# Waits carried by the operation itself on four engines of a fused attention and feed-forward kernel

**Trace summary.** How to read it: one execution, slowest core, us unless ns; L and a number is a source line. 1 busy time by engine, 2 the same in 40 slices (tenths; PEclk the granted TensorE clock), 3 DMA queues, 4 the chain that set the end, 5 groups by cost and what they waited for, 6 DMA issues and landing times.

```text
span 910.4 us, 14881 instructions; the slowest of 8 cores (902.9 to 910.4 us)
## 1 busy us (share of the span) xinstructions
PE 761.3 (84%) x4852; PEld 424.7 (47%) x4852; DVE 676.7 (74%) x977; ACT 409.7 (45%) x660; POOL 81.6 (9%) x129
## 2 busy tenths in 40 slices
PE   0287868469786979668687999999999999999998
PEld 0132323123333323222374768567585775847645
DVE  1457668858888877789889699979689595995751
ACT  1577977346856567566353425134060331604200
POOL 3121110001000011001100001000000000001010
PEclk9998999566675598889898999999999999999999
DMA  8999798999438687777795033323041231313031
GB/s 195 233 234 247 153 236 183 221 218 217 115 132 190 198 284 224 228 247 252 202 256 184 24 47 63 55 36 82 2 69 48 47 70 16 56 24 47 1 82 58
DMA packets 60459, 124.69 MB, mean 137 GB/s; under 512 B 22488, under 2 KB 29024, under 8 KB 56288
## 3 DMA queue, kind: packets, MB, share of 16 engines
q0 software_dynamic: 22384, 54.80, 30.4%
q1 hardware_dynamic: 38000, 68.94, 25.2%
HBM read 112.45 MB, written 25.17 MB: 151 GB/s over the span
## 4 chain that ended last, share of the span: by engine, by line
PE 54%; DMA 14%; DVE 13%; issue 9%; ACT 5%; SPq 3%; POOL 1%; DVEq 1%; ACTq 0%; POOLq 0%
PE psY L885 11%; PE psX L885 11%; PE psOT L866 11%; PE psV L866 5%; PE psS L866 5%; DMA xs<-xoth 3%; DMA gat<-gat 3%; DMA WA<-wv_in 3%; SPq L430 2%; DMA wst<-wfc_in 2%; PE psOT L762 2%; PE psY L697 2%; DVE wfcT L1059 2%; DMA wpT<-wpq_scr 1%; DVE nmf L1098 1%
## 5 line engine op out<-in xcount | busy, mean ns | idle before, releaser
L885 PE MATMUL psX<-wpT,hq 128*128 128x512 bf16 x448 | 134.4, 381 | 5.5 <-DVE hq L1233 3.6
L885 PE MATMUL psY<-wpT,hq 128*128 128x512 bf16 x448 | 134.2, 381 | 0.0
L1491 ACT ACTIVATE h<-psV,bfc 128x256 f32<-128x256 f32 x64 | 30.3, 474 | 193.7 <-PE psV L866 193.7
L1202 DVE TENSOR_REDUCE hpart<-h 128x256 f32<-128x1024 f32 x56 | 107.9, 1927 | 7.7 <-ACT h L1491 7.7
L866 PE MATMUL psOT<-xqT,wfcT 128*128 128x256 bf16 x896 | 107.1, 273 | 0.1
L866 PEld LDWEIGHTS psOT<-xqT,wfcT 128*128 128x128 bf16 x896 | 87.6, 98 | 10.5 <-issue 0.4
L697 PE MATMUL psY<-lnT,WA 128*128 128x512 bf16 x256 | 63.6, 400 | 22.6 <-ACT lnT L1353 17.2
L1231 DVE TENSOR_TENSOR hq<-h,hM 128x1024 bf16<-128x1024 f32 x64 | 78.1, 1220 | 1.8 <-DVE hM L1213 1.8
L866 PE MATMUL psV<-xqT,wfcT 128*128 128x256 bf16 x512 | 67.2, 275 | 7.3 <-DMA xqT<-xq1a 6.0
L885 PEld LDWEIGHTS psX<-wpT,hq 128*128 128x128 bf16 x448 | 44.1, 98 | 58.0 <-issue 7.4
L1491 ACT ACTIVATE h<-psOT,bfc 128x256 f32<-128x256 f32 x112 | 52.9, 473 | 37.2 <-PE psOT L866 37.1
(11 more groups left out here) (166 smaller groups left out, 1244.8 us busy)
## 6 DMA issues: line engine op xcount, KB each, us to landing
wst<-wfc_in SPq DMA_DIRECT2D x16, 1024.0 KB, 7.1
wst<-wpj_in SPq DMA_DIRECT2D x16, 1024.0 KB, 9.8
xs<-xoth POOLq DMA_DIRECT2D x24, 512.0 KB, 10.9
xr<-xown POOLq DMA_DIRECT2D x16, 512.0 KB, 8.7
wpq_scr<-uq SPq DMA_DIRECT2D x16, 512.0 KB, 7.5
xt<-y SPq DMA_DIRECT2D x16, 512.0 KB, 4.1
wpT<-wpq_scr SPq DMA_DIRECT2D x16, 512.0 KB, 8.7
y<-ob POOLq DMA_DIRECT2D x28, 256.0 KB, 4.8
```

The lines of the kernel that those rows point to most:

```text
L885: return E.matmul(ps.rearrange("p (c n) -> p c n", n=64), hq[(8 * g + e // 4) % 12][:, e % 4, 128 * u:128 * u + 128], wpT[:, 8 * hf:8 * hf ...
L1202: E.tensor_reduce(out=dst, in_=h[:, 4 * c:4 * c + 4, :].rearrange("p e t -> p t e"), axis=AXX, op=ALU.max, apply_absolute_value=True).then ...
L1491: E.activation(out=h[:, e, :], in_=fbank[b][:, 0:256], func=ACT.Gelu, bias=bfc[:, e:e + 1]).then_inc(s_gelu, 1)
```

**Old kernel.**

| what | value |
|---|---|
| measured time, median of 3 | 911.73 us (907.98 to 922.56) |
| profiled execution | 911.96 us, span of its slowest core 910.4 us |
| TensorE busy | 761.3 us (84%) |
| VectorE busy | 676.7 us (74%), 977 instructions |
| ScalarE busy | 409.7 us (45%), 660 instructions |
| GpSimd busy | 81.6 us (9%) |
| chain that ended last, by share | TensorE 54%, DMA 14%, VectorE 13%, issue 9%, ScalarE 5%, DMA queue 3% |

**Task.**

```python
# attention: every token looks at the 128 means of 64 tokens that end at or before it
a = layernorm(x)
summary = windowed_mean(a, 64)                       # [2, 128, 1024]
q, k, v = a @ Wq + bq, summary @ Wk + bk, summary @ Wv + bv      # 16 heads of 64
x = x + (softmax(mask(q k^T / 8)) v) @ Wo + bo
# feed-forward, block floating point: blocks of 32 along K share an exponent, 3 mantissa bits
h = block_quant(layernorm(x)) @ block_quant(w_fc).T + b_fc       # 4096 hidden
x = x + block_quant(gelu(h)) @ block_quant(w_proj).T + b_proj
```

**Change tried.** On VectorE, ScalarE, GpSimd and the DMA queue (SyncE), one `E.wait_ge(s, n)` ahead of an operation is removed, and the operation gets `._wait_ge(s, n)` with the same semaphore and value. Where an operation has more than one wait, the others stay in front as instructions. TensorE's program is not touched, and neither is any operation, tile, transfer or order. The pattern, from each engine:

```diff
# DMA queue
-                        E.wait_ge(s_round, round_done(n))
-                        E.dma_start(out=wpq_blocks[i], in_=uq[i % 2]).then_inc(s_uq[i % 2], 16)
+                        E.dma_start(out=wpq_blocks[i], in_=uq[i % 2])._wait_ge(s_round, round_done(n)).then_inc(s_uq[i % 2], 16)
...
# GpSimd
-                    E.wait_ge(s_xsum, t + 1)
-                    E.dma_start(out=y_out[128 * t:128 * t + 128, :], in_=xa_buf[t % 4]).then_inc(s_xm[t % 4], 16)
+                    E.dma_start(out=y_out[128 * t:128 * t + 128, :], in_=xa_buf[t % 4])._wait_ge(s_xsum, t + 1).then_inc(s_xm[t % 4], 16)
...
# VectorE: statistics (one of two waits), variance (one of three), maxima, rounding
-                    E.wait_ge(s_stats, stats_done(k, 0) - 1)
                     if k >= 2:
                         E.wait_ge(s_rstd, 2 * k - 2)
-                    E.bn_aggr(out=mva[kk][:, 0, :], in_=bnh).then_inc(s_stats, 1)
+                    E.bn_aggr(out=mva[kk][:, 0, :], in_=bnh)._wait_ge(s_stats, stats_done(k, 0) - 1).then_inc(s_stats, 1)
...
                     E.wait_ge(s_var, 2 * k + 1)
-                    E.wait_ge(s_sums, 2 * k + 2)
                     if k >= 2:
                         E.wait_ge(s_rstd, 2 * k - 2)
...
-                        E.wait_ge(s_max, MAX0[n] + 1)
-                        halve(u3, 512).then_inc(s_max, 1)
+                        halve(u3, 512)._wait_ge(s_max, MAX0[n] + 1).then_inc(s_max, 1)
...
-                        E.wait_ge(s_round, ROUND0[n] + 1)
-                        top(gat[g].rearrange("p c n -> p (c n)"), 256).then_inc(s_round, 1)
+                        top(gat[g].rearrange("p c n -> p (c n)"), 256)._wait_ge(s_round, ROUND0[n] + 1).then_inc(s_round, 1)
...
-                    E.wait_ge(s_round, add_done(n))
-                    E.tensor_tensor(out=u4, in0=u4, in1=mb, op=ALU.subtract).then_inc(s_round, 1)
+                    E.tensor_tensor(out=u4, in0=u4, in1=mb, op=ALU.subtract)._wait_ge(s_round, add_done(n)).then_inc(s_round, 1)
...
# ScalarE
-                    E.wait_ge(s_rden, 2 * n + 1)
-                    E.activation(out=rTs[k], in_=rTs[k], func=ACT.Exp, scale=-1.0).then_inc(s_rden, 1)
+                    E.activation(out=rTs[k], in_=rTs[k], func=ACT.Exp, scale=-1.0)._wait_ge(s_rden, 2 * n + 1).then_inc(s_rden, 1)
```

More of the change, by code:

```diff
@@ L451, in load_x2 @@
                     E.wait_ge(s_sums, 2 * NSTEP)
-                E.dma_start(out=xt, in_=y_out[128 * t:128 * t + 128, :]).then_inc(s_xt, 16)
+                E.dma_start(out=xt, in_=y_out[128 * t:128 * t + 128, :])._wait_ge(s_xm[t % 4], 16 * (t // 4 + 1)).then_inc(s_xt, 16)
             def turn_x2(g, u):
-                E.wait_ge(s_x2q, 5 * (2 * g + u) + 5)
                 if g == 0:
@@ L462, in turn_x2 @@
                 E.dma_start_transpose(out=xqTs[x2_key(g)][:, :, 128 * u:128 * u + 128],
-                                      in_=xq_at(g, u)).then_inc(s_xq[u], 16)
+                                      in_=xq_at(g, u))._wait_ge(s_x2q, 5 * (2 * g + u) + 5).then_inc(s_xq[u], 16)
             def norm2():
@@ L485, in sync_program @@
                     E.wait_ge(s_sq, 16)
-                E.wait_ge(s_gelu, e + 1)
-                E.dma_start(out=wpT[:, c].rearrange("p e n -> p (e n)"), in_=wpq_blocks[c]).then_inc(s_wp[c // 4], 16)
+                E.dma_start(out=wpT[:, c].rearrange("p e n -> p (e n)"), in_=wpq_blocks[c])._wait_ge(s_gelu, e + 1).then_inc(s_wp[c // 4], 16)
                 if e == 1:
@@ L511, in sync_program @@
                 col = 512 * (a % 2) + lo
-                E.wait_ge(s_fin, n + 1)
                 E.dma_start(out=y_out[128 * (14 + a // 2):128 * (15 + a // 2), col:col + w],
-                            in_=ob[a][:, lo:lo + w]).then_inc(s_ye[a], 16)
+                            in_=ob[a][:, lo:lo + w])._wait_ge(s_fin, n + 1).then_inc(s_ye[a], 16)
             for k in range(4):
@@ L565, in value_weights @@
                     if n == 31:
-                        E.wait_ge(s_query, 32)
-                        E.dma_start(out=WA, in_=wv_in.rearrange("(j p) n -> p j n", p=128)).then_inc(s_WA, 16)
+                        E.dma_start(out=WA, in_=wv_in.rearrange("(j p) n -> p j n", p=128))._wait_ge(s_query, 32).then_inc(s_WA, 16)
                     yield
@@ L583, in prep @@
                     if s == NSLOT - 1:
-                        E.wait_ge(s_key, NSLOT)
-                        E.dma_start(out=WB, in_=wo_in.rearrange("(j p) n -> p j n", p=128)).then_inc(s_WB, 16)
+                        E.dma_start(out=WB, in_=wo_in.rearrange("(j p) n -> p j n", p=128))._wait_ge(s_key, NSLOT).then_inc(s_WB, 16)
                     yield
@@ L596, in prep @@
                     if s == NSLOT - 1:
-                        E.wait_ge(s_value, NSLOT)
-                        E.dma_start(out=brow, in_=bo_in).then_inc(s_brow, 16)
+                        E.dma_start(out=brow, in_=bo_in)._wait_ge(s_value, NSLOT).then_inc(s_brow, 16)
                         load_xa(2)
@@ L634, in gpsimd_program @@
                         "q": value_weights(), "k": prep(), "x": scores(), "p": project(), "z": next_xa()})
-            E.wait_ge(s_proj, 16)
-            E.dma_start(out=bpb, in_=bpj_in.broadcast_to([128, D])).then_inc(s_brow, 16)
+            E.dma_start(out=bpb, in_=bpj_in.broadcast_to([128, D]))._wait_ge(s_proj, 16).then_inc(s_brow, 16)
             for n in range(4 * (NGRP - 1)):
@@ L640, in gpsimd_program @@
                 t, k = 2 * g + a // 2, out_buffer(g, a)
-                E.wait_ge(s_res, n + 1)
                 E.dma_start(out=y_out[128 * t:128 * t + 128, 512 * (a % 2):512 * (a % 2) + 512], in_=ob[k],
-                            accum_op=ALU.add).then_inc(s_y[k], 16)
+                            accum_op=ALU.add)._wait_ge(s_res, n + 1).then_inc(s_y[k], 16)
         def tensor_program(E):
@@ L956, in variance @@
                     a = acs[k % 2]
[L957 removed]
                     E.scalar_tensor_tensor(out=a[:, 2:3], in0=a[:, 0:1], scalar=-1.0 / D ** 2, in1=a[:, 0:1],
[L959 removed]
+                                           op0=ALU.mult, op1=ALU.mult)._wait_ge(s_sums, 2 * k + 1).then_inc(s_var, 1)
                     E.wait_ge(s_var, 2 * k + 1)
[L961 removed]
                     if k >= 2:
@@ L964, in variance @@
                     E.scalar_tensor_tensor(out=mva[k % 2][:, 1, 1:2], in0=a[:, 1:2], scalar=1.0 / D, in1=a[:, 2:3],
-                                           op0=ALU.mult, op1=ALU.add).then_inc(s_var, 1)
+                                           op0=ALU.mult, op1=ALU.add)._wait_ge(s_sums, 2 * k + 2).then_inc(s_var, 1)
                     yield
@@ L1009, in maxima @@
                         halve(u3, 1024).then_inc(s_max, 1)
-                        E.wait_ge(s_max, MAX0[n] + 1)
-                        halve(u3, 512).then_inc(s_max, 1)
+                        halve(u3, 512)._wait_ge(s_max, MAX0[n] + 1).then_inc(s_max, 1)
                         yield
[L1013 to L1018, removed]
+                        halve(u3, 256)._wait_ge(s_max, MAX0[n] + 2).then_inc(s_max, 1)
+                        halve(u3, 128)._wait_ge(s_max, MAX0[n] + 3).then_inc(s_max, 1)
+                        top(u, 64)._wait_ge(s_max, MAX0[n] + 4).then_inc(s_max, 1)
                         yield
@@ L1022, in maxima @@
                     halve(u3, 512).then_inc(s_max, 1)
-                    E.wait_ge(s_max, MAX0[n] + 1)
-                    halve(u3, 256).then_inc(s_max, 1)
+                    halve(u3, 256)._wait_ge(s_max, MAX0[n] + 1).then_inc(s_max, 1)
                     yield
                     g = gat_of(i)
-                    E.wait_ge(s_max, MAX0[n] + 2)
                     if i in (7, 8):
@@ L1032, in maxima @@
                     E.tensor_tensor(out=gat[g][:, 3, :].rearrange("p (g c) -> p g c", g=2), in0=u3[:, :, 0:128],
-                                    in1=u3[:, :, 128:256], op=ALU.max).then_inc(s_max, 1)
+                                    in1=u3[:, :, 128:256], op=ALU.max)._wait_ge(s_max, MAX0[n] + 2).then_inc(s_max, 1)
                     yield
@@ L1069, in prep @@
                     n = 8 if s < 2 else 4
-                    E.wait_ge(s_add, 6 * s + 6)
-                    E.tensor_reduce(out=smn[R, 0:1], in_=psX[R, :], axis=AXX, op=ALU.add).then_inc(s_smn, 1)
-                    E.wait_ge(s_smn, 2 * s + 1)
+                    E.tensor_reduce(out=smn[R, 0:1], in_=psX[R, :], axis=AXX, op=ALU.add)._wait_ge(s_add, 6 * s + 6).then_inc(s_smn, 1)
                     E.tensor_scalar(out=smn[R, 1:2], in0=smn[R, 0:1], scalar1=-1.0 / D, scalar2=None,
-                                    op0=ALU.mult).then_inc(s_smn, 1)
+                                    op0=ALU.mult)._wait_ge(s_smn, 2 * s + 1).then_inc(s_smn, 1)
                     yield
@@ L1081, in prep @@
                     E.tensor_copy(out=summT[:, :, R], in_=psO_b16[:, 0:256].rearrange("p (j c) -> p j c", c=32)
-                                  ).then_inc(s_summT, 1)
```

(96 more changed lines are left out.)

30 lines of the change are left out of this document (6 added, 24 removed).

**After the run.** Run time went down by 1.4%.

The kernel after the change takes 897.48 us (median of 4 runs, 895.71 to 898.01). The ratio to the kernel before is 0.9861, 95% interval 0.9819 to 0.9902: 1.4% faster, which is 12.7 us of 911.0 us (the median of before in the later rounds). Ratios leave out the executions in which some cores showed a lower granted clock and which took longer, while a median counts them. The mean span of the 8 cores in the profiled executions went from 905.8 to 892.4 us.

What follows compares the result with a forecast made beforehand. In the first 500 us no engine is full and work passes between engines; afterwards TensorE bounds. VectorE's 13 us and ScalarE's 3 us, counted half, give 8 us of 911.7: 903.5 us, range 893 to 910.

Steps and rivals of the forecast that it cites:

- The second part gives nothing.: From about 500 us on the change has nothing to take hold of; TensorE is busy throughout 600 to 700 us.
- A semaphore instruction is worth about 0.065 us on an exposed pair: Between dependent VectorE operations: gap 0.11 us with one wait in front, 0.17 with two, 0.24 with three; about 0.065 each.
- VectorE saves 13 us between dependent operations (200 of 280), ScalarE 3 us.: First 500 us: some 200 VectorE operations x 0.065 = 13 us; 60 ScalarE logarithm and exponential pairs, about 3 us.
- Half of it arrives.: Of what VectorE and ScalarE save in the first 500 us, half was counted: 8 us of 911.7.
- DMA arrivals, TensorE's stretches and waits that remain in front take no part.: In the first 500 us these were taken to gain nothing, so only half the saving was counted.
- Most of the issue share in the chain that ended last is longer pieces, which stay.: Between 226 and 262 us issue has 31.9% of the chain, mostly longer pieces with the engine working off other instructions.
- The way to slower: an operation that carries its wait can no longer begin before its forerunner's end.: On VectorE, 0.08 us lost on 200 operations of the path would be 16 us, so 928 us; slower given 0.03.

**Why the prediction was right in direction and range, and where it was short.**

The main cause: on VectorE a wait that stands as an instruction of its own holds up the operation behind it by 0.07 us, wherever that operation could otherwise start, and the change takes 753 of 1220 such instructions away, 495 of them ahead of the first 660 operations, which end at 500 to 515 us. With VectorE's waits for itself alone carried by the operations the kernel was 7.0 us faster than the 911.0 us of before, with VectorE's waits for other engines and DMAs alone 3.7 us, with those of ScalarE, GpSimd and the DMA queue alone 1.5 us. Together that is 12.2 us, of the 12.7 us that the whole change gives (0.0139 x 911.0); the intervals reach about 3, 2 and 1.5 us to each side, and 4 us for the whole change. The mean span of the 8 cores in the same runs gives 7.5, 3.7 and 1.0 us, and 12.8 us for the whole change. With the whole change made and VectorE's waits for itself put back in front as instructions, while the operations went on carrying them, only 4.6 us were left.

TensorE's clock brought at most a small part of the gain. The granted clock of the profiled executions went from 0.9005 to 0.9058 (mean of the 8 cores), but up to VectorE's operation 640 TensorE's matmuls were busy for 346.5 us before and 344.2 us after, so shorter matmuls account for some 2 us at most.

Idle time of VectorE over its first 660 operations, mean of the 8 cores in us; overlaps are starts before the forerunner's end:

| kernel | under 0.3 us | 0.3 us and over | overlaps | all |
|---|---|---|---|---|
| before | 34.0 | 98.1 | -25.1 | 107.0 |
| full change | 14.9 | 107.1 | -27.0 | 95.0 |
| VectorE's waits for itself alone carried | 16.3 | 110.5 | -25.9 | 100.9 |
| VectorE's waits for others alone carried | 33.3 | 94.4 | -26.6 | 101.1 |
| ScalarE, GpSimd and DMA queue alone | 34.1 | 97.1 | -25.4 | 105.8 |
| full change, VectorE's waits for itself also in front | 33.4 | 95.3 | -26.6 | 102.1 |

Point by point:

- *The second part gives nothing.* Right: VectorE's operation 750 starts 13.9 us earlier and its last 13.4 us earlier. TensorE is busy for all 100 us between 600 and 700 us in both kernels.
- *A semaphore instruction is worth about 0.065 us on an exposed pair (an operation right behind the one it depends on).* Right: the gap of a pair on the tile gat fell from 0.11 to 0.04 us, and rose again to 0.10 us when the instruction was put back in front of an operation that carries the same wait.
- *VectorE saves 13 us between dependent operations (200 of 280), ScalarE 3 us.* Too low by about a quarter. With VectorE's waits for itself alone carried, its idle times under 0.3 us fell by 17.7 us (34.0 to 16.3), which at 0.07 us is about 250 pairs; ScalarE's fell by 4.2 us (7.9 to 3.7) with ScalarE, GpSimd and the DMA queue alone changed. The total of 280 was right (283 such instructions went from the first part), but not its item of 64 for the statistics: 40 aggregates carry a wait for VectorE itself, and the 24 variance operations carry one for ScalarE.
- *Half of it arrives.* Less: of those 17.7 us, 7.0 reached the end (40%). The rest came back as longer waits of VectorE for others: idle times of 0.3 us and over rose from 98.1 to 110.5 us. The terms that the sum counted, 8 us in all, were measured at 7.0 + 1.5 = 8.5 us. That agreement is partly luck: the saving was put too low and the share that arrives, for which no reason was given, too high.
- *DMA arrivals, TensorE's stretches and waits that remain in front take no part.* This is the step that failed. An arrival is no earlier by itself, but VectorE used to pass a semaphore instruction after it: the maximum into nmf started 92.5 ns after TensorE's release and starts 23 ns after it, the product into qT 94 and 23 ns after ScalarE's. With only these waits carried the kernel gained 3.7 us (interval 1.9 to 5.6): a term that the sum left out, and most of the distance between the forecast gain of 8 us and the measured 12.7. Operations that keep a wait in front took part as well: in a sum on VectorE that follows TensorE, has two waits and keeps the late one in front, 162 ns became 93.
- *Most of the issue share in the chain that ended last is longer pieces, which stay.* They did not stay. Issue in the chain went from 81.4 to 46.3 us (mean of the 8 cores), its pieces of 0.3 us and over from 48.3 to 28.7 us and the shorter ones from 33.0 to 17.6 us. That is 35 us less issue for a gain of some 13 us, so part of the time is now put down to other entries of the chain, and the share of issue is no measure of what the wait instructions cost. Why the longer pieces shrank stays open.
- *The way to slower: an operation that carries its wait can no longer begin before its forerunner's end.* It does not happen: the overlaps went from 25.1 to 27.0 us in all, and the rounding's addition into uq, which carries its wait after the change, begins 82 ns before its forerunner's end in both kernels (median).

So 897.48 us came out below the 903.5 us forecast, inside the range of 893 to 910 and within 2%, by a mechanism seen rightly but counted at only one of the two kinds of place where it acts on VectorE.

**What to carry to other kernels.**

A wait as an instruction of its own cost about 0.07 us on VectorE wherever the operation behind it could otherwise start, be it behind its own forerunner or behind a release by another engine; count both. What is saved on an engine is not what the kernel gains: of the 17.7 us between VectorE's own operations 7.0 us (40%) reached the end, as the work passes between several engines. If an operation has several waits, let it carry the one that comes last. With the late one of two carried, a sum on VectorE started 23 ns after TensorE's release instead of 162, and with the late one left in front 93. An engine that mostly waits for others gains little: ScalarE shed 4.2 us of short idle time, and the kernel gained 1.5 us with GpSimd and the DMA queue changed as well. TensorE's 759 wait instructions were left as they were, and no run shows what they cost.

**What the runs showed of the hardware.**

The price is per instruction and adds up: from release to start VectorE took 93 ns with one semaphore instruction to pass, 162 with two, and 23 with the wait carried. ScalarE took 84 ns with one (the copy into qT from TensorE's psY), 138 with two, and 23 carried, so the first cost 61 ns and the second 54. On VectorE the instruction itself lasts 21 ns in the trace, a third of what it costs. The wait is not always paid: many operations of VectorE begin about 83 ns before their forerunner's end with a wait instruction in front, as the wait is passed while the forerunner still runs.

With its first wait carried, ScalarE's first table load, 1.28 us long, no longer stands behind that wait: it starts at 1.06 us instead of 13.9 to 15.2 us (cores 0 and 7), and the first activation starts 1.3 us earlier (14.9 us for 16.2, mean of the 8 cores, with ScalarE, GpSimd and the DMA queue alone changed). At ScalarE's operation 50 nothing of this is left (70.8 and 70.5 us).

The Trainium skill, "Perfetto Trace Analysis", section "Identifying Dependency Chains", says that instructions waiting on multiple engines may have EventSemaphore instructions inserted ahead of them with the additional wait conditions. The trace agrees, though here the program writes these instructions itself: the second variance operation waits for three semaphores, and with one of them carried it still has two such instructions and 0.17 us of idle time ahead of it.

The Trainium skill, "VectorE: DVE Perf Modes", section "The DRAIN you can't avoid", tells of 8 copies that took 13.88 us with a semaphore after each and also with one after the last, so that the semaphore cost nothing extra. No run here repeats that chain of copies. In this kernel the increments are the same before and after; what costs is a wait as an instruction ahead of a dependent operation, whose gap is 0.10 to 0.11 us with it and 0.03 to 0.04 us without.
